# A decoder layer on one core: centred qkv weights for the first layer norm, and w_down rounded by GpSimd

## What was changed

The first layer norm is no longer applied to x. VectorE sums each row of w_qkv, ScalarE centres the rows (256 times the weight minus the row's sum), and TensorE transposes x itself. The inverse deviation, divided by 256, scales keys and values as ScalarE copies them, and the queries' deviation scales the exponential, now three instructions for each half instead of one. The sum and the difference that round w_down run on GpSimd; VectorE only limits the magnitudes, after the first query-key product, and ScalarE makes the magnitudes between the first keys and values. The gate weights' maxima move behind the first half's dot products. w_qkv is loaded ahead of the tiles 2 and 3, the context ahead of the gate weights; the transposes of w_proj move between the energies; the start has five warm-up products instead of eight.

```diff
-    WARM_UP_START, WARM_UP_LAST, WARM_UP_END = 8, 3, 1
+    WARM_UP_START, WARM_UP_LAST, WARM_UP_END = 5, 3, 1
...
             load_x(sp, 0, 0, 2, x_in[0])
+            sp.dma_start(wqkv_sb[:, :, :], w_qkv.rearrange("(t p) i -> p t i", p=P)).then_inc(wqkv_in, 16)
             load_x(sp, 0, 2, SEQ, x_in[1])
-            sp.dma_start(wqkv_sb[:, :, :], w_qkv.rearrange("(t p) i -> p t i", p=P)).then_inc(wqkv_in, 16)
...
-            normalise(0)
-
-
+            inverse_deviation_1(0)
             gp.wait_ge(w_scale_ready, 1)
             for t in range(KC):
                 i = WT + t
                 gp.tensor_scalar(wd_val[:, t, :], wd_sb[:, t, :], w_inv[:, i:i + 1], 1.0, ALU.mult, ALU.mult
                                  ).then_inc(wd_over_scale, 1)
-            normalise(1)
+            gp.wait_ge(wd_limited, 1)
+            gp.wait_ge(wd_over_scale, KC)
+            gp.tensor_tensor(wd_val, wd_big, wd_val, ALU.add).then_inc(wd_summed, 1)
+            gp.wait_ge(wd_summed, 1)
+            gp.tensor_tensor(qwd[:, :, 0:FF], wd_big, wd_val, ALU.subtract).then_inc(qwd_ready, 1)
+            inverse_deviation_1(1)
             gp.wait_ge(wproj_in, 16)
...
+            inputs_T(0, (6, 7), 0)
             for c in range(KC):
                 for r in range(QKV // P):
+                    if c == 0:
+                        pe.wait_ge(wqkv_centred, r + 1)
                     last = pe.transpose(bank[4 + c][:, r * P:(r + 1) * P], wqkv_sb[:, r, c * P:(c + 1) * P], ident[:, :])
                 last.then_inc(wT_ps, 1)
-            norm_T(0, (6, 7), 0)
-            norm_T(0, (6, 7), 1)
+            inputs_T(0, (6, 7), 1)
...
             for s in range(SEQ):
+                if s == 2:
+                    pe.wait_ge(wproj_ordered, KC)
+                    for c in range(KC):
+                        for t in range(KC):
+                            last = pe.transpose(bank[0][:, c * HID + t * P:c * HID + (t + 1) * P],
+                                                wproj_ord[:, t, c * P:(c + 1) * P], ident[:, :])
+                    last.then_inc(wT_ps, 1)
                 pe.wait_ge(qkT_out, 2 if s < 2 else 4)
...
+            def centre():
+
+                act.wait_ge(wqkv_summed, 1)
+                for r in range(QKV // P):
+                    act.activation(wqkv_sb[:, r, :], wqkv_sb[:, r, :], ACT.Identity, bias=wqkv_negsum[:, r:r + 1],
+                                   scale=float(HID)).then_inc(wqkv_centred, 1)
...
-                copy(kv_sb[:, h * SEQ + s, :], bank[QKV_BANKS[h][s]][:, HID:QKV]).then_inc(kv_out, 1)
+                copy(kv_sb[:, n, :], bank[QKV_BANKS[h][s]][:, HID:QKV], scale=rstd[:, 0, n:n + 1]).then_inc(kv_out, 1)
...
+            centre()
+            pair_out(xT, 0, 0, (6, 7), xT_ps, xT_out)
+            queries_keys_values_T(0)
+            queries_keys_values_T(1)
+            pair_out(xT, 0, 1, (6, 7), xT_ps, xT_out)
             keys_values(0, 0)
+            down_over_scale(0)
             keys_values(0, 1)
-            normalise(1)
+            down_over_scale(1)
...
             exp_scores(0)
+            for s in range(2):
+                keys_values(1, s)
             act.wait_ge(wT_ps, 4)
             copy(wprojT[:, :, :], bank[0][:, :].rearrange("p (a c) -> p a c", a=KC)).then_inc(wT_out, 1)
-            for s in range(2):
-                keys_values(1, s)
             over_scale(0, FT)
...
+            def query_key_value_sums():
+                dve.wait_ge(wqkv_in, 16)
+                v.tensor_reduce(wqkv_negsum[:, :], wqkv_sb[:, :, :], AX.X, ALU.add, negate=True).then_inc(wqkv_summed, 1)
+
             def statistics(h):
                 for n in range(h * SEQ, (h + 1) * SEQ):
+                    if n == 2:
+                        query_key_value_sums()
...
+                    if h == 0 and q == 1:
+                        limit_down()
...
+                if h == 0:
+                    gate_up_maxima(0)
...
-                statistics(1)
-                gate_up_maxima(0).then_inc(dve_step, 1)
-                steps[0] += 1
+
+            def limit_down():
                 dve.wait_ge(wd_scaled, KC)
-                round_fp8(qwd[:, :, 0:FF], wd_val, wd_big, w_round, wd_over_scale, KC)
-
-            def round_fp8(dst, val, big, ready, val_ready, count):
-
-                dve.wait_ge(val_ready, count)
-                step(v.scalar_tensor_tensor(val, big, M_LEAST, val, ALU.max, ALU.add))
-                v.scalar_tensor_tensor(dst, big, M_LEAST, val, ALU.max, ALU.subtract).then_inc(ready, 1)
+                v.tensor_scalar(wd_big, wd_big, M_LEAST, None, ALU.max).then_inc(wd_limited, 1)
```

More of the change, by code:

```diff
@@ L67, in decoder_layer_kernel @@
         x2_sb = x1_sb
[L68 to L71, removed]
+        dev_sb = sb("dev_sb", [P, NT, HID])
+        xT = sb("xT", [P, KC, NT * P])
+        x1T = xT
         ctx_sb = sb("ctx_sb", [P, SEQ * CTXT, CD])
@@ L96, in decoder_layer_kernel @@
         sc_inv = sb("sc_inv", [P, HALVES, QS, HEADS])
-        attT = z1_sb[:, :, :].rearrange("p n i -> p (n i)").rearrange(
+        attT = dev_sb[:, :, :].rearrange("p n i -> p (n i)").rearrange(
             "p (h c t) -> p h c t", h=HALVES, c=KC)
@@ L103, in decoder_layer_kernel @@
         squares = sb("squares", [P, NT, HID], BF16)
+        q_scale = sb("q_scale", [P, NT])
         veps = sb("veps", [P, 3, NT])
@@ L106, in decoder_layer_kernel @@
         neg_half = sb("neg_half", [P, SEQ])
-        neg_mean = sb("neg_mean", [P, NT])
+        wqkv_negsum = sb("wqkv_negsum", [P, QKV // P])
         z_negstep = sb("z_negstep", [P, NT])
-        shift = sb("shift", [P, NT])
         fp8_div = sb("fp8_div", [P, 2])
@@ L125, in decoder_layer_kernel @@
         w_big = sb("w_big", [P, WT, HID], BF16)
-        wd_big = w_big[:, 0:FT, :].rearrange("p t i -> p (t i)")[:, 0:KC * FF].rearrange("p (t i) -> p t i", t=KC)
-        wd_val = sb("wd_val", [P, KC, FF])[:, :, :]
         qgu = sb("qgu", [P, WT, HID], BF16)
@@ L148, in decoder_layer_kernel @@
         t_big = sb("t_big", [P, 2, FF], BF16)
+        wd_val, wd_big = t_sb[:, :, :], t_big[:, :, :]
         t_max = sb("t_max", [P, NT])
@@ L214, in decoder_layer_kernel @@
         qwdT_stored, qwdT_in = sem("qwdT_stored"), sem("qwdT_in")
+        wd_limited, wd_summed, qwd_ready = sem("wd_limited"), sem("wd_summed"), sem("qwd_ready")
         gate_summed, z_summed = sem("gate_summed"), sem("z_summed")
@@ L220, in decoder_layer_kernel @@
                              "y_ready"))
-        ln1_step, rstd1_ready, shift1_ready, veps2_ready, veps3_ready, rstd2_ready, rstd3_ready = (
-            sem(n) for n in ("ln1_step", "rstd1_ready", "shift1_ready", "veps2_ready", "veps3_ready", "rstd2_ready", "rstd3_ready"))
+        veps1_ready, rstd1_ready, veps2_ready, veps3_ready, rstd2_ready, rstd3_ready = (
+            sem(n) for n in ("veps1_ready", "rstd1_ready", "veps2_ready", "veps3_ready", "rstd2_ready", "rstd3_ready"))
         var_ready = [sem("var2_ready"), sem("var3_ready")]
         sc_masked, sg_scaled, o_scale_ready = (sem(n) for n in ("sc_masked", "sg_scaled", "o_scale_ready"))
-        z1_ready = [sem("z1_first3"), sem("z1_last")]
-        z_part, dev_ready = sem("z_part"), sem("dev_ready")
-        (wT_ps, ctxT_ps, z1T_ps, qkT_ps, qkv_ps, energy_ps, qwT_ps, attT_ps, proj_ps,
+        q_scale_ready = sem("q_scale_ready")
+        wqkv_summed, wqkv_centred, dev_ready = sem("wqkv_summed"), sem("wqkv_centred"), sem("dev_ready")
+        (wT_ps, ctxT_ps, xT_ps, qkT_ps, qkv_ps, energy_ps, qwT_ps, attT_ps, proj_ps,
          x1T_ps, w_row_ps, xm_ps, probsT_ps, qxT_ps, gate_ps, up_ps, qtT_ps, down_ps) = (
-            sem(n) for n in ("wT_ps", "ctxT_ps", "z1T_ps", "qkT_ps", "qkv_ps", "energy_ps",
+            sem(n) for n in ("wT_ps", "ctxT_ps", "xT_ps", "qkT_ps", "qkv_ps", "energy_ps",
                              "qwT_ps", "attT_ps", "proj_ps", "x1T_ps", "w_row_ps", "xm_ps", "probsT_ps",
                              "qxT_ps", "gate_ps", "up_ps", "qtT_ps", "down_ps"))
-        (wT_out, ctxT_out, z1T_out, qkT_out, kv_out, xexp_done, exp_done, w_val_ready,
+        (wT_out, ctxT_out, xT_out, qkT_out, kv_out, xexp_done, exp_done, w_val_ready,
          w_big_ready, qwT_out, attT_out, x1T_out, w_row_out, z_val_ready, z_big_ready, qxT_out, silu_done,
          t_val_ready, t_big_ready, qtT_out, probsT_out, pv0_ready, x1_out, wd_scaled) = (
-            sem(n) for n in ("wT_out", "ctxT_out", "z1T_out", "qkT_out", "kv_out", "xexp_done",
+            sem(n) for n in ("wT_out", "ctxT_out", "xT_out", "qkT_out", "kv_out", "xexp_done",
                              "exp_done", "w_val_ready", "w_big_ready", "qwT_out",
@@ L276, in _ @@
             load_x(sp, 1, 0, SEQ, x_in[2])
+            sp.dma_start(wx_sb[:, 0, :], w_q).then_inc(wx_in, 16)
+            sp.dma_start(wx_sb[:, 1, :], w_k).then_inc(wx_in, 16)
+            sp.dma_start(bx_sb[:, 0:1], b_q.rearrange("(p w) -> p w", w=1)).then_inc(wx_in, 16)
```

(83 more changed lines are left out.)

## The program it belongs to

```python
def layernorm(x):  return (x - mean(x)) / sqrt(var(x) + 1e-5)
x = x + attn(layernorm(x))        # qkv = z @ w_qkv.T (256 -> 384), 16 heads, 4 kv heads; @ w_proj.T
x = x + xattn(layernorm(x), ctx)  # softmax((ctx Wq + bq)(ctx Wk + bk)^T), applied to z
x = x + ffn(layernorm(x))         # silu(z @ q(w_gate).T) * (z @ q(w_up).T), rounded, @ q(w_down).T
# q(W): W / (max|row| / 448), rounded to float8_e4m3, times the row's scale
```

## Baseline

| quantity | value |
|---|---|
| median of 3 runs | 115.49 us (115.08 to 115.79) |
| the profiled execution's own time | 115.28 us |
| its span in the profile | 113.4 us |
| granted TensorE clock, mean | 0.88 |
| VectorE (DVE) busy | 100.0 us, 88% |
| TensorE (PE) busy | 86.4 us, 76% |
| ScalarE (ACT) busy | 80.8 us, 71% |
| GpSimd (POOL) busy | 60.2 us, 53% |

### One profiled run, no edit

The page is one execution under the profiler, slowest core; times in us unless marked ns, Lnnn a source line. Parts: engine busy times, 40 slices in busy tenths (PEclk is TensorE's granted clock), DMA queues, the critical chain, the costliest instruction groups (busy, mean ns, idle before and its releaser), DMA issues.

```text
span 113.4 us, 1671 instructions
## 1 busy us (share of the span) xinstructions
PE 86.4 (76%) x505; PEld 63.5 (56%) x505; DVE 100.0 (88%) x193; ACT 80.8 (71%) x179; POOL 60.2 (53%) x89
## 2 busy tenths in 40 slices
PE   3935999999999998999949995191893396275970
PEld 3825757468996876889727782140541254133850
DVE  0459699999999999999986998999999999999961
ACT  3137967798199959969988888975584765947750
POOL 7056895005920994778886925505409717324040
PEclk9995589999999999999999999955579959975599
DMA  2999990000000004301002200000000110102004
GB/s 79 223 388 349 261 293 3 0 6 0 0 3 0 3 2 171 135 26 46 23 23 64 81 0 0 0 0 0 0 0 0 49 46 0 46 9 81 11 3 136
DMA packets 8403, 7.26 MB, mean 64 GB/s; under 512 B 1565, under 2 KB 7786, under 8 KB 8394
## 3 DMA queue, kind: packets, MB, share of 16 engines
q1 hardware_dynamic: 7466, 6.79, 19.3%
q0 software_dynamic: 192, 0.36, 1.0%
q10 hardware_dynamic: 736, 0.00, 0.4%
HBM read 5.74 MB, written 1.42 MB: 63 GB/s over the span
## 4 chain that ended last, share of the span: by engine, by line
PE 47%; DVE 29%; issue 8%; ACT 7%; DMA 4%; POOL 1%; SPq 0%; DVEq 0%; ACTq 0%; POOLq 0%
PE psum L482 9%; PE psum L519 6%; PE psum L567 5%; PE psum L507 5%; PE psum L495 4%; DMA x_sb<-in_x_dram 4%; PE psum L461 3%; PE psum L668 3%; PE psum L621 3%; PE psum L688 3%; DVE t_sb L1209 3%; DVE qt L1241 3%; DVE area L1232 2%; DVE x_sb L1188 2%; DVE x_sb L1164 2%
## 5 line engine op out<-in xcount | busy, mean ns | idle before, releaser
L428 POOL TENSOR_TENSOR area<-area,wsb_gu 128x704 f32<-128x704 f32 (+1 forms) x9 | 13.5, 1510 | 15.2 <-DVE qt L1241 7.8
L567 PE MATMUL psum<-qguT,qxT 128*128 128x352 bf16 x64 | 15.1, 377 | 0.9 <-DVE area L1199 0.6
L621 PE MATMUL psum<-qwdT,qtT 128*128 128x256 bf16 x48 | 8.2, 323 | 5.2 <-ACT qtT L786 5.2
L397 POOL TENSOR_SCALAR wgu_sb<-wgu_sb,w_inv 128x256 f32<-128x256 f32 x11 | 7.3, 684 | 8.3 <-ACT w_big L789 8.3
L482 PE MATMUL psum<-wqkvT,z1T 128*128 128x384 f32 (+1 forms) x32 | 11.0, 504 | 0.0
L606 PE MATMUL psum<-identb,qt 128*128 128x128 bf16 x48 | 5.1, 252 | 7.4 <-DVE qt L1241 7.4
L567 PEld LDWEIGHTS psum<-qguT,qxT 128*128 128x128 bf16 x64 | 6.8, 113 | 5.8 <-DVE area L1199 1.2
L433 POOL TENSOR_TENSOR x_sb<-o,x_sb 128x256 f32<-128x256 f32 x7 | 5.7, 826 | 8.0 <-DVE o L1250 5.6
L890 ACT ACTIVATE area<-area,z_scale 128x704 f32<-128x704 f32 (+1 forms) x9 | 7.2, 811 | 3.9 <-DVE area L1199 3.8
L789 ACT ACTIVATE t_big<-t_sb,t_inv 128x704 bf16<-128x704 f32 x8 | 7.0, 881 | 3.9 <-DVE t_inv L1226 3.5
L495 PE MATMUL psum<-ident,area 128*128 128x128 f32 x80 | 9.6, 278 | 0.0
(11 more groups left out here) (133 smaller groups left out, 245.0 us busy)
## 6 DMA issues: line engine op xcount, KB each, us to landing
out_dram<-x_sb SPq DMA_DIRECT2D x8, 128.0 KB, 1.7
wd_sb<-in_L_ffn_w_down_dram SPq DMA_DIRECT2D x2, 352.0 KB, 5.7
wsb_gu<-scale_rows SPq DMA_DIRECT2D x2, 352.0 KB, 3.8
wgu_sb<-in_L_ffn_w_gate_dram SPq DMA_DIRECT2D x1, 640.0 KB, 8.0
wgu_sb<-in_L_ffn_w_up_dram SPq DMA_DIRECT2D x1, 640.0 KB, 6.0
x_sb<-in_x_dram SPq DMA_DIRECT2D x2, 256.0 KB, 3.7
x_sb<-in_x_dram SPq DMA_DIRECT2D x1, 512.0 KB, 7.0
ctx_sb<-in_ctx_dram SPq DMA_DIRECT2D x1, 512.0 KB, 8.4
```

The costliest lines, as they stand in the source:

```text
L397: gp.tensor_scalar(wgu_sb[:, i, :], wgu_sb[:, i, :], w_inv[:, i:i + 1], 1.0, ALU.mult, ALU.mult).then_inc(w_val_ready, 1)
L428: gp.tensor_tensor(sg[:, n % 2, lo:hi], sg[:, n % 2, lo:hi], wsb_gu[:, 1, lo:hi], ALU.mult).then_inc(sg_scaled, 1)
L567: last = pe.matmul(bank[FFN_BANKS[a][k]][:, 0:FH], qxT[:, n, c, :], qguT[:, c, a, k * FH:(k + 1) * FH], start=(c == 0), stop=(c == KC - 1))
L621: last = pe.matmul(bank[b][:, 0:HID], qtT[:, n % 2, t, :], qwdT[:, t, :], start=(t == 0), stop=(t == FT - 1))
```

## A guess before measuring

VectorE was taken as the limit up to 17.88 us, with keys waiting for TensorE. First products end 1.85 us earlier, maxima put 1.75 us back, score centring gains 0.1 to 0.2 us; forecast 115.2 us, between 113.6 and 117.1.

## Timing with the edit

The edit saved 1.4% of the run time.

The changed kernel takes 113.70 us (median of 4 runs, 113.39 to 114.20) against 115.45 us in the same comparison: ratio 0.9858, 95% interval 0.9824 to 0.9892. It is 1.75 us, or 1.4%, faster. The profiled execution took 113.80 us, its span is 111.9 us. VectorE is busy for 97.9 us instead of 100.0, GpSimd for 61.2 instead of 60.2.

A forecast was written before the change was run, and what follows sets the result against it.

The forecast's parts named there:

- the case held likeliest: Whole kernel: a time within 1% of the kernel before, chance 0.37, against 0.35 for faster and 0.28 for slower.
- VectorE is the limit ahead of the query-key products, and the first two tokens' keys are ready before it: Up to 17.88 us, VectorE sums and rounds w_down in 1.63 and 1.70 us with the first two keys in SBUF.
- Most of the removed work becomes waiting for TensorE: First query-key products: 3.33 us of rounding leaves VectorE, yet they end only 1.85 us earlier, near 18.7 us.
- Six centring passes take about twice the 1.57 us of three, so qkv starts near 10.9 us: ScalarE's centring after the sums: qkv starts 0.7 us earlier, third and fourth tokens' keys come near 16.2 and 17.5 us.
- The qkv products, whose length the forecast kept: TensorE's qkv products: start near 10.9 us instead of 11.57, with third and fourth tokens' keys near 16.2 and 17.5 us.
- The maxima put 1.75 us back: VectorE's gate maxima, moved behind the first products, give back 1.75 us of the 1.85 us gained there.
- VectorE gains 0.1 to 0.2 us where the scores are centred: Centring of the scores on VectorE: a gain of 0.1 to 0.2 us.
- The strongest way to the other side, a stall at the gate sum behind GpSimd: GpSimd's sum and difference take about 6 us ahead of ordering w_proj; VectorE stalls about 2 us, kernel takes 117.3 us.

## Afterwards

### Why the prediction was right in its mechanism and short in its size

The forecast was 115.2 us with a range of 113.6 to 117.1; measured were 113.70 us, 0.10 us inside the range's lower end. That it held owes something to luck: the case held likeliest, within 1% of the kernel before, did not come.

The main cause: VectorE sets the time of the first half of the kernel, and the change ends its first query-key products at 17.51 instead of 20.55 us, of which the gate maxima, moved behind them, take 1.5 us back. The rest stays to the end: in the kernel before, the changed one and four variants, the shift of VectorE's third layer norm maxima and the shift of the whole execution agree within 0.3 us. Both parts of the change add to it. With w_down's rounding moved alone the kernel took 114.12 us against 115.49 (ratio 0.9910), with all of the change but that 114.87 us (0.9952), with both 113.70 against 115.45 (0.9858). Not isolated is how much of the earlier start of the qkv products (the products with w_qkv) is due to the centred weights, and how much to the new order of the loads and the shorter warm-up.

- *VectorE is the limit ahead of the query-key products, and the first two tokens' keys are ready before it.* Right as to the limit: VectorE rounded w_down from 14.59 to 17.96 us without a gap. Of the keys only the first token's lay ready all that time, from 13.98 us; the second's came at 15.64 us.
- *Most of the removed work becomes waiting for TensorE.* Right as a mechanism, too strong in size: the query-key products ended 3.04 us earlier and not 1.85. The changed kernel waits 2.05 us for keys, and giving the 3.24 us of rounding back to VectorE ahead of the products moves their end by only 0.87 us. That the gain were simply the work removed is refuted by this run.
- *Six centring passes take about twice the 1.57 us of three, so qkv starts near 10.9 us.* This step failed. w_qkv has 384 rows, three tiles of 128, so there are three passes; they took 1.30 us, and qkv started at 9.74 us. The keys of the third and fourth token came at 14.96 and 16.25 us instead of 16.2 and 17.5, and the query-key products ended 1.2 us before the 18.7 us forecast. That is most of the 1.5 us by which the forecast was high.
- *The qkv products, whose length the forecast kept.* They took 6.10 us instead of 6.39. In the profiled execution of the kernel before, the granted clock of TensorE read 0.50, its lower level of 1.2 GHz, from 9 to 15 us, and in that of the changed kernel from 10 to 12 us. That the clock made them shorter is not shown: with the rounding alone given back to VectorE it read 1.00 from 6 to 18 us, and the products took 6.21 us. These are the windows of TensorE, before (first fence) and changed (second): stretch, its length, TensorE's busy time and instructions, granted clock, DMA share, GB/s.

```profile
9.00:10.00 1.00, 0.32 (x2) 0.50 1.09 362
...
14.00:15.00 1.00, 1.00 (x3) 0.50 1.13 297
15.00:16.00 1.00, 1.00 (x4) 0.85 1.10 348
```

```profile
9.00:10.00 1.00, 0.80 (x6) 0.72 1.20 292
...
11.00:12.00 1.00, 1.00 (x2) 0.50 1.16 312
12.00:13.00 1.00, 1.00 (x3) 0.57 1.10 345
13.00:14.00 1.00, 1.00 (x4) 1.00 1.14 301
```

- *The maxima put 1.75 us back.* Right: 1.5 us by the rows. With these maxima done in VectorE's wait for keys the kernel took 113.26 us, which is not clear of noise from 113.70.
- *VectorE gains 0.1 to 0.2 us where the scores are centred.* Not there: that subtraction takes 0.36 us in both kernels. A gain of 0.23 us came behind it, in the division and the weighted values.
- *The strongest way to the other side, a stall at the gate sum behind GpSimd.* The price was right, 5.76 us against some 6. The stall did not come: ordering w_proj behind it took 0.74 us where it had taken 2.12 us before, and the gate values were ready 0.15 us before VectorE's gate sum, where it had been 1.06 us. The margin is that thin.

### What to carry to other kernels

Before pricing work taken from a busy engine, look for what it would then wait for, and count only the time up to that. Measure the parts of a change alone and together: here 0.5% and 0.9% alone make 1.4% together, so the gains added up. Count the passes of a loop from the tensor's shape before multiplying a duration by them.

### What the hardware showed beyond that

With the maxima moved into VectorE's wait, a subtraction of two tiles in SBUF that takes 0.36 us took 0.89 us, beside a GpSimd difference that began before it, and ended 0.21 us after it; a scale of 11 columns took 0.40 us instead of 0.17 beside GpSimd's copies. Together that is 0.76 of the 1.36 us by which VectorE was ahead of the changed kernel. The Trainium skill, "SBUF — State Buffer", section "Who interferes with whom", says that a VectorE instruction with two SBUF inputs contends with a GpSimd instruction that reads SBUF, over ports that the two share; the subtraction's 0.89 us agrees. The same may show the other way round in the kernel before, where GpSimd's copies of w_proj took 2.12 us beside VectorE's rounding difference and 0.74 us in the changed kernel without it. No run here isolates it.

GpSimd's sum of two tiles of 1,408 columns took 2.89 us where VectorE's, which also limits the magnitudes, took 1.63, a ratio of 1.8. The Trainium skill, "GPSIMD Engine Reference", section "Elementwise — side-by-side cycle accounting", gives 1.96 for an addition of 2,048 columns of fp32; with one bf16 input here, that is near.

Holding the qkv products back by 1.22 us moved their end by 2.00 us, since they took 6.88 us instead of 6.10. The granted clock of TensorE stayed under full speed until 16 us, and until 13 us in the changed kernel. It read 0.92 from 8 to 9 us, with TensorE busy for 0.93 us, and 0.50 from 9 us on, so it fell ahead of the 1.51 us in which TensorE waited. But the reading does not by itself tell how fast the products run. With the rounding given back to VectorE the twelve qkv products of 384 columns took 600 ns in the mean under a clock that read 1.00, near the 615 ns of the kernel before, where it read 0.50 until 15 us; with the gate maxima in VectorE's wait, also at 1.00, they took 486 ns.
